# Seven feed-forward pairs between the groups of the input norm, and an attention bias that reads one SBUF tensor

## The chip, the cores and the metric

One core of a Trainium2 chip. The metric is the device time of one execution, in microseconds (us). The kernel before took 154.49 us, the median of three runs (154.23 to 155.99). Engines are named as the profile names them: PE is TensorE, DVE VectorE, ACT ScalarE, POOL GpSimd, SP SyncE, whose queue issues nearly all DMAs.

## The reference

`x` has 4 batches of 1024 tokens of 128 channels, 32 tiles of 128 tokens in all. It is normalised per token, and attention and a feed-forward part both start from that:

```python
xn = layernorm(x)
# attention: combined weights, batch norm over all tokens, causal softmax, two projections
xa = xn @ (W_attn + (A @ B).reshape(...)).T
xa = (xa - mean) * rsqrt(var + EPS) * gamma + beta        # mean and var over all 4096 tokens
q, k, v = split(xa)
y = softmax(causal(q @ k.T / sqrt(128))) @ v
y = (y @ W_proj.T) @ (W_proj + (pA @ pB).reshape(...)).T
# feed-forward: ternary weights, width 512
h = gelu(xn @ absmean(W_fc).T)
f = layernorm(h, ln_w, ln_b) @ absmean(W_proj_ffn).T
out = x + y + f
```

## The kernel before

Every engine runs a list of instructions written out by hand, and semaphores join the lists. Nothing is reordered, so what stands behind a waiting instruction on its engine waits too.

**Input norm.** Eight groups of four tiles (`ln_norm(g)`, 0 to 7). DVE takes the statistics (`ln_block`, L590 and L593), POOL raises them to the power -0.5 and makes the offset (`ln_r` L314, `ln_nb` L316), ACT normalises three (from group 5 on two) tiles of a group (L425) and POOL the rest (L323). PE transposes the four tiles and adds up their Gram matrix (`ln_products`, L790 and L793), ACT and DVE copy the transposes out as a high and a low half (`x_hi` L430, `x_low` L567). Blocks 4 and 5 of the statistics each serve two groups, so that POOL takes the power of eight columns at once.

**Feed-forward.** Sixteen pairs of tiles. PE: up products (`ffn_up`, L822 and L823). ACT: two gelus (L439) and the high half (`g_high`, L447). DVE: statistics (`f_stats`). POOL: the low half (`split_low`, L348). SP: two DMA transposes (L274), high and low. PE five steps later: `ffn_down` (L876 to L881). DVE: `ffn_finish` (L627), which needs POOL's `inverse_std` (L355 to L357), one for four pairs. `W_PF` and the layer norm's weights give `w_centred` and its halves `w_hi` and `w_lo`.

**Batch norm.** From the Gram matrix and the combined weights DVE gets sums (`norm_sums`), POOL makes nine small operations of them (L384 to L393, `bn_w`), ACT scales weights (L499, L500), PE folds them (`folded_weights`, L909 to L914), DVE and PE take their maxima (`weight_maxima`, L676 to L679; `maxima_across`, L921; `weight_scales`), ACT and DVE split them (`split_weights`, `weights_low`). Only then can a query group (`("qu", g)`, four tiles: L927 to L937) be computed.

**Attention.** 19 units of up to eight key tiles. PE: scores into one of three slots of two PSUM banks (L949 to L952). DVE: maxima (`row_max`, L724) and the bias of the exponential (`nbias`, L727). ACT: exponentials twice, once in half and once in full precision (L530). POOL: the low half. SP: two transposes. PE five steps later: values (L969 to L975). DVE: `finish` (L735, L740).

**The order.** `STREAM` lists what the engines go through after the norm: `ffn`, `qu` and `att` items. The slots of PSUM follow that list, an item taking the slot of the third before it. `E_BUFS` (4) lets ACT be at most four items ahead of POOL, `ET_BUFS` (6) bounds the transposes ahead of PE.

Of the kernel before, what the change touches and what calls it, by code (L numbers as in the profile page):

```python
# [7 lines left out]
ALU = mybir.AluOpType  # L8
# [3 lines left out]
P = 128  # L12
# [3 lines left out]
GT = 4  # L16
# [37 lines left out]
ACT_TILES = [3, 3, 3, 3, 3, 2, 2, 2]  # L54
# [4 lines left out]
STREAM = ([("ffn", k) for k in range(5, 12)]  # L59
          + [("qu", 0), ("ffn", 12), ("qu", 1), ("ffn", 13), ("qu", 2), ("ffn", 14), ("qu", 3), ("ffn", 15)]  # L60
          + [("att", 0), ("att", 1), ("att", 2), ("qu", 4), ("att", 3), ("att", 4), ("att", 5), ("qu", 5), ("att", 6), ("att", 7),
             ("att", 8), ("qu", 6), ("att", 9), ("att", 10), ("att", 11), ("qu", 7)]
# [13 lines left out]
def block_kernel(nc, x_d, w_d, lora_d, out_d):  # L76
    x_v = x_d.rearrange("b (n p) c -> p (b n) c", p=P)
    out_v = out_d.rearrange("b (n p) c -> p (b n) c", p=P)
    with ExitStack() as ctx:
# [73 lines left out]
        log_es = sb("log_es", [P, 2])  # L153
# [23 lines left out]
        pf32_done = sem("pf32_done")  # L177
# [115 lines left out]
        def _(pool):  # L293
# [7 lines left out]
            seq.mark(nc.gpsimd.memset(log_es[:], math.log(ES)))  # L301
# [4 lines left out]
            seq.mark(nc.gpsimd.memset(az[:], 0.0))  # L306
# [18 lines left out]

            ln_norm(0)
            ln_norm(1)
            ln_norm(2)
            ln_norm(3)
            seq.settle()  # L330

            pool.wait_ge(lora_in, 16)
            for m in range(3):
                spread = az[:, m, :].rearrange("r (i three) -> r i three", three=3)[:, :, m]
                nc.gpsimd.tensor_copy(spread, lora_sb[:, L_AT:L_AT + C]).then_inc(consts, 1)
            ln_norm(4)
            ln_norm(5)
# [28 lines left out]
            for k in range(NK):  # L366
# [3 lines left out]
                if k == 0:  # L370

                    pool.wait_ge(wq_pf_done, 1)
                    pool.wait_ge(lnw_done, 1)
                    nc.gpsimd.tensor_tensor(w_ln[:], wq_pf[:], lnw_s[:].unsqueeze(2).broadcast_to([P, HC, C]), ALU.mult).then_inc(wln_done, 1)
                if k == 2:

                    pool.wait_ge(wcentred_done, 1)
                    pool.wait_ge(whi_done, 1)
                    nc.gpsimd.tensor_tensor(w_lo[:], w_centred[:], w_hi[:], ALU.subtract).then_inc(wlo_done, 1)
                if k == 4:  # L380
# [25 lines left out]
        def _(act):  # L406
# [41 lines left out]

            ln_norm(0)
            ln_norm(1)  # L450
            x_hi(0)
            ln_norm(2)
            x_hi(1)
            weight_sum(0, W_FC, wfc_in)
            ln_norm(3)
            x_hi(2)
            weight_sum(1, W_PF, w_in)
            x_hi(3)
            ln_norm(4)
# [23 lines left out]
            act.wait_ge(wcentred_done, 1)
            nc.scalar.activation(w_hi[:], w_centred[:], ACT.Copy).then_inc(whi_done, 1)
            gelu(6)
            gelu(7)
            g_high(3)
# [53 lines left out]
            ffn_front(4)  # L541
            for kind, k in STREAM:
# [20 lines left out]
        def _(dve):  # L563
# [38 lines left out]
            def lnw_scales():  # L602
# [5 lines left out]
                nc.vector.tensor_tensor(lnw_s[:], lnw_c, ffn_scale[:, 1:2].broadcast_to([P, HC]), ALU.mult).then_inc(lnw_done, 1)  # L608
# [12 lines left out]
            def ffn_finish(m):  # L621
# [3 lines left out]
                for t in range(2):  # L625
# [24 lines left out]
            x_low(5)  # L650
            f_stats(1)
# [381 lines left out]
```

## Time and profile before

| | |
|---|---|
| median of three runs | 154.49 us (154.23 to 155.99) |
| profiled execution, its own time | 152.82 us |
| its span | 150.9 us |
| busy: PE, DVE, ACT, POOL | 125.5, 118.8, 110.8, 112.1 us |
| chain that ended last | PE 46%, DVE 19%, DMA 9%, ACT 8%, POOL 7%, issue 6% |
| PE's granted clock | 1.0 but for 8.4 to 11.8 us and the last 6 |

The span runs from the first instruction to the last, and all times of the trace are counted from its start. A stretch of the trace ends where a new kind of work begins on PE: up to 8.31 us data and constants arrive, then norm and feed-forward overlap, at 68.49 the first scores start and at 114.40 those of unit 12, after which no query group is left.

### The profile page before, as it was taken

How to read it: one execution, taken by the hardware profiler on the slowest of the kernel's cores; microseconds unless marked ns; L12 is line 12 of the kernel's file. 1: busy time of each engine (PE TensorE's matmuls, PEld its weight loads, DVE VectorE, ACT ScalarE, POOL GpSimd, SP SyncE). 2: the span in 40 equal slices, each digit the busy share in tenths (PEclk: the TensorE clock that was granted, in tenths of full speed). 3: DMA queues.
4: the chain of work that ended last, by engine and by line, in shares of the span. 5: the costliest groups of instructions: out<-in, count | busy, mean ns of one | idle time of the engine just before them, and what ended most of it. 6: DMA issues, size and time to landing. Idle time of an engine off the chain costs nothing.

```text
span 150.9 us, 3772 instructions
## 1 busy us (share of the span) xinstructions
PE 125.5 (83%) x1347; PEld 98.3 (65%) x1347; DVE 118.8 (79%) x346; ACT 110.8 (73%) x181; POOL 112.1 (74%) x109
## 2 busy tenths in 40 slices
PE   5579999949977999999999848968986699985612
PEld 5489766827865777777877637755765487864512
DVE  0899999397877799999778994995995898993311
ACT  3179898779998799997886769759649939973000
POOL 6488689949999999999997538777656785995000
PEclk9969999999999999999999999999999999999975
DMA  4993012896876999999999886994999899989767
GB/s 140 287 313 150 0 32 41 161 189 104 111 139 120 129 223 170 165 192 163 191 191 179 154 156 78 146 191 85 107 222 217 156 154 198 174 157 189 146 108 209
DMA packets 80706, 23.52 MB, mean 156 GB/s; under 512 B 72176, under 2 KB 80368, under 8 KB 80688
## 3 DMA queue, kind: packets, MB, share of 16 engines
q1 hardware_dynamic: 80608, 23.09, 86.9%
q8 instruction: 11, 0.18, 0.5%
q10 hardware_dynamic: 80, 0.20, 0.4%
q14 instruction: 7, 0.06, 0.1%
HBM read 3.35 MB, written 2.10 MB: 36 GB/s over the span
## 4 chain that ended last, share of the span: by engine, by line
PE 46%; DVE 19%; DMA 9%; ACT 8%; POOL 7%; issue 6%; SPq 2%; ACTq 0%; POOLq 0%; DVEq 0%
DMA eT<-e_split 6%; DVE nmax L724 6%; DVE nbias L727 5%; PE banks L949 4%; PE banks L950 3%; PE banks L951 3%; PE banks L876 3%; PE banks L822 3%; DMA x_sb<-x_dram 3%; PE banks L793 3%; PE banks L881 3%; PE banks L877 3%; PE banks L823 3%; POOL e_split L348 3%; PE banks L975 3%
## 5 line engine op out<-in xcount | busy, mean ns | idle before, releaser
L348 POOL TENSOR_TENSOR e_split<-e,e_split 128x1024 f16<-128x1024 f32 (+1 forms) x35 | 72.4, 2081 | 16.9 <-ACT e L530 16.0
L530 ACT ACTIVATE e_split<-banks,nbias,amax 128x1024 f16<-128x1024 f32 (+7 forms) x32 | 25.4, 844 | 14.9 <-DVE nbias L727 14.9
L724 DVE TENSOR_REDUCE nmax<-banks 128x1 f32<-128x1024 f32 (+7 forms) x32 | 22.9, 750 | 7.8 <-PE banks L952 7.7
L530 ACT ACTIVATE e<-banks,nbias,amax 128x1024 f32<-128x1024 f32 (+7 forms) x32 | 25.4, 851 | 0.0
L969 PE MATMUL banks<-u_hi,eT 128*128 128x129 f16 x144 | 20.0, 222 | 5.2 <-DMA eT<-e_split 3.3
L949 PE MATMUL banks<-xT_hi,qT_hi 128*128 128x512 f16 (+3 forms) x48 | 15.7, 327 | 8.1 <-ACT e L530 6.1
L615 DVE BATCH_NORM_STATS2 fst<-e 128x6 f32<-128x512 f32 x32 | 20.5, 681 | 2.1 <-ACT e L439 2.0
L970 PE MATMUL banks<-u_lo,eT 128*128 128x128 f16 x144 | 20.0, 221 | 0.0
L969 PEld LDWEIGHTS banks<-u_hi,eT 128*128 128x128 f16 x144 | 14.2, 99 | 6.6 <-issue 4.2
L727 DVE SCALAR_TENSOR_TENSOR nbias<-nmax,amax,log_es 128x2 f32<-128x2 f32 (+1 forms) x19 | 17.5, 920 | 0.7
L876 PE MATMUL banks<-w_hi,eT 128*128 128x128 f16 x128 | 17.7, 219 | 0.0
L877 PE MATMUL banks<-w_lo,eT 128*128 128x128 f16 x128 | 17.7, 219 | 0.0
L439 ACT ACTIVATE e<-banks 128x512 f32<-128x512 f32 x32 | 17.3, 595 | 0.5 <-PE banks L823 0.5
L447 ACT ACTIVATE e_split<-e 128x1024 f16<-128x1024 f32 x16 | 16.9, 1055 | 0.4
L950 PE MATMUL banks<-xT_lo,qT_hi 128*128 128x512 f16 (+3 forms) x48 | 15.6, 326 | 0.0
L951 PE MATMUL banks<-xT_hi,qT_lo 128*128 128x512 f16 (+3 forms) x48 | 15.4, 326 | 0.0
L975 PE MATMUL banks<-u_hi,eT 128*128 128x129 f16 x144 | 13.7, 223 | 1.6 <-DMA eT<-e_split 1.6
L970 PEld LDWEIGHTS banks<-u_lo,eT 128*128 128x128 f16 x144 | 14.2, 99 | 0.0
L876 PEld LDWEIGHTS banks<-w_hi,eT 128*128 128x128 f16 x128 | 12.5, 98 | 2.1 <-DVE x_sb L627 0.8
L822 PE MATMUL banks<-wq_fc,xT_hi 128*128 128x512 f16 x32 | 12.2, 381 | 1.9 <-ACT e L439 1.9
L877 PEld LDWEIGHTS banks<-w_lo,eT 128*128 128x128 f16 x128 | 12.5, 98 | 1.1
L425 ACT ACTIVATE xn_ring<-x_sb,ln_nb,ln_r 128x128 f32<-128x128 f32 x21 | 8.9, 485 | 5.3 <-POOL ln_nb L316 5.3
(159 smaller groups left out, 305.4 us busy)
## 6 DMA issues: line engine op xcount, KB each, us to landing
out_dram<-x_sb SPq DMA_DIRECT2D x6, 256.0 KB, 2.9
eT<-e_split SPq DMA_TRANSPOSE x70, 3.3
x_sb<-x_dram SPq DMA_DIRECT2D x4, 256.0 KB, 4.7
x_sb<-x_dram SPq DMA_DIRECT2D x2, 512.0 KB, 7.2
w_sb<-w_dram SPq DMA_DIRECT2D x1, 775.0 KB, 7.8
out_dram<-x_sb SPq DMA_DIRECT2D x2, 192.0 KB, 2.5
w_sb<-w_dram SPq DMA_DIRECT2D x1, 256.0 KB, 5.4
lora_sb<-lora_dram ACTq DMA_DIRECT2D x1, 192.0 KB, 4.5
```

The lines of the kernel that those rows point to most:

```text
L348: nc.gpsimd.tensor_tensor(e_split[:, buf, 1, 0:width(k)], e32[:, buf, 0:width(k)], e_split[:, buf, 0, 0:width(k)], ALU.subtract).then_inc( ...
L530: last = nc.scalar.activation(to[:, P * first:P * (first + i + 1)], scores_of(a, first, i + 1), ACT.Exp, bias=nbias[:, a % S_BUFS, s:s + 1 ...
L615: nc.vector.bn_stats(fst[:, n, :], e32[:, m % E_BUFS, H * t:H * (t + 1)]).then_inc(fst_done, 1)
L724: seq.mark(nc.vector.tensor_reduce(nmax[:, k % S_BUFS, s:s + 1], scores_of(k, first, i + 1), axis=AXX, op=ALU.max, negate=True))
L727: nc.vector.scalar_tensor_tensor(nbias[:, k % S_BUFS, 0:n], nmax[:, k % S_BUFS, 0:n], amax[:, 8:9], log_es[:, 0:n], ALU.mult, ALU.add).the ...
L876: mm(to, eT[:, buf, 0, HC * t + c, :], w_hi[:, c, :], start=(c == 0), stop=False)
L877: mm(to, eT[:, buf, 0, HC * t + c, :], w_lo[:, c, :], start=False, stop=False)
L949: mm(to, qT_hi[:, query], xT_hi[:, keys], start=opens, stop=False, skip_group_check=True)
L950: mm(to, qT_hi[:, query], xT_lo[:, keys], start=False, stop=False, skip_group_check=True)
L951: mm(to, qT_lo[:, query], xT_hi[:, keys], start=False, stop=hi < end, skip_group_check=True)
L969: mm(to, eT[:, buf, 0, first + j, :], u_hi[:, n, 0:SUM_COL], start=(j == 0), stop=False)
L970: mm(to[:, 0:C], eT[:, buf, 0, first + j, :], u_lo[:, n, :], start=False, stop=False)
```

## The change

1. **Loads.** `W_FC` is loaded second, right behind the first block of `x`, and the other weights third from last, ahead of the two large blocks of `x`.
2. **Norm and pairs.** The pairs 0 to 6 stand between the groups of the norm on every engine (before, 0 to 3 with 4 behind them, and the first one after group 3). Their up products, gelus, high halves, statistics and low halves come one pair per group. ACT normalises three tiles of each group. `ffn_down(0)` and `(1)` come before the stream, which begins with pair 7.
3. **Batch norm.** POOL's small operations follow pair 7 (before, pair 4), the fold comes at pair 10 (before 8), the maxima at 11 (9), the split at 12 (10).
4. **Queries.** Two query groups come before the first attention unit, six behind it (before, four and four).
5. **LoRA.** The copies that spread one LoRA matrix go from POOL to ACT.
6. **DVE.** `nbias` is made by one TENSOR_SCALAR per segment from `nmax`, a pointer scalar and a constant, without the tensor `log_es`; `m_diag` reads an identity that PE puts into PSUM; `lnw_s` is made column by column.

```diff
-ACT_TILES = [3, 3, 3, 3, 3, 2, 2, 2]
+ACT_TILES = [3] * NG
-STREAM = ([("ffn", k) for k in range(5, 12)]
-          + [("qu", 0), ("ffn", 12), ("qu", 1), ("ffn", 13), ("qu", 2), ("ffn", 14), ("qu", 3), ("ffn", 15)]
+LN_PAIRS = 7
+STREAM = ([("ffn", k) for k in range(LN_PAIRS, 14)]
+          + [("qu", 0), ("ffn", 14), ("qu", 1), ("ffn", 15)]
...
             for k, (first, end) in enumerate(LN_BLOCKS):
-                if k == 4:
+                sp.dma_start(x_sb[:, first:end, :], x_v[:, first:end, :]).then_inc(x_in[k], 16)
+                if k == 0:
                     sp.dma_start(w_sb[:, W_FC:W_PF], w_d[:, W_FC:W_PF]).then_inc(wfc_in, 16)
-                sp.dma_start(x_sb[:, first:end, :], x_v[:, first:end, :]).then_inc(x_in[k], 16)
-            sp.dma_start(w_sb[:, W_PF:], w_d[:, W_PF:]).then_inc(w_in, 16)
+                if k == 3:
+                    sp.dma_start(w_sb[:, W_PF:], w_d[:, W_PF:]).then_inc(w_in, 16)
...
+            def lora_spread():
+
+                act.wait_ge(lora_in, 16)
+                act.wait_ge(consts, 4)
+                for m in range(3):
+                    spread = az[:, m, :].rearrange("r (i three) -> r i three", three=3)[:, :, m]
+                    last = nc.scalar.activation(spread, lora_sb[:, L_AT:L_AT + C], ACT.Copy)
+                last.then_inc(az_done, 1)
...
             ln_block(0)
-            ln_block(1)
-            ln_block(2)
-            ln_block(3)
-            x_low(0)
-            ln_block(4, (1,))
             threshold(0)
             quantise(0, w_sb[:, W_FC:W_FC + H], wq_fc[:]).then_inc(wq_fc_done, 1)
+            ln_block(1)
+            x_low(0)
+            ln_block(2)
+            f_stats(0)
+            ln_block(3)
+            x_low(1)
...
-                nc.vector.tensor_tensor(m_diag[:], ident[:].unsqueeze(1).broadcast_to([P, 2, P]),
-                                        amax[:, 0:2].unsqueeze(2).broadcast_to([P, 2, P]), ALU.mult).then_inc(m_spread, 1)
+                for j in range(2):
+                    last = nc.vector.tensor_scalar(m_diag[:, j, :], banks[:, 4, 2 * P:3 * P], amax[:, j:j + 1], None, ALU.mult)
+                last.then_inc(m_spread, 1)
...
-                nc.vector.scalar_tensor_tensor(nbias[:, k % S_BUFS, 0:n], nmax[:, k % S_BUFS, 0:n], amax[:, 8:9], log_es[:, 0:n],
-                                               ALU.mult, ALU.add).then_inc(nb_done, 1)
+                for s in range(n):
+                    last = nc.vector.tensor_scalar(nbias[:, k % S_BUFS, s:s + 1], nmax[:, k % S_BUFS, s:s + 1], amax[:, 8:9], math.log(ES),
+                                                   ALU.mult, ALU.add)
+                last.then_inc(nb_done, 1)
```

**ACT in the norm, before**, from the third group on (`xn_ring` is a normalised tile, `xT_hi` the copied transposes, `abs_junk` a weight sum, `e` a gelu, `e_split` a pair's high half):

```order
L425 ACTIVATE xn_ring<-x_sb,ln_nb,ln_r 128x128 x3
L430 ACTIVATE xT_hi<-banks 128x512
L417 ACTIVATE abs_junk,wabs<-w_sb 128x512
L425 ACTIVATE xn_ring<-x_sb,ln_nb,ln_r 128x128 x3
L430 ACTIVATE xT_hi<-banks 128x512
L417 ACTIVATE abs_junk,wabs<-w_sb 128x512
L430 ACTIVATE xT_hi<-banks 128x512
L425 ACTIVATE xn_ring<-x_sb,ln_nb,ln_r 128x128 x3
L439 ACTIVATE e<-banks 128x512 x2
```

**And now**, from the first group on:

```order
L432 ACTIVATE xn_ring<-x_sb,ln_nb,ln_r 128x128 x3
L437 ACTIVATE xT_hi<-banks 128x512
L446 ACTIVATE e<-banks 128x512 x2
L432 ACTIVATE xn_ring<-x_sb,ln_nb,ln_r 128x128 x3
L454 ACTIVATE e_split<-e 128x1024
L437 ACTIVATE xT_hi<-banks 128x512
L446 ACTIVATE e<-banks 128x512 x2
L424 ACTIVATE abs_junk,wabs<-w_sb 128x512
L432 ACTIVATE xn_ring<-x_sb,ln_nb,ln_r 128x128 x3
L454 ACTIVATE e_split<-e 128x1024
```

Before, the first gelus stand behind five groups; now two gelus stand behind every group, and the next group's tiles behind those.

**POOL in the norm**, the difference from the third group on (`ln_r` and `ln_nb` serve the next one or two groups, `e_split` is a pair's low half, `az` the LoRA spread, `w_ln` the layer norm's weights):

```order
+L335 TENSOR_TENSOR e_split<-e,e_split 128x1024
 L314 TENSOR_TENSOR ln_r<-ln_arg,neg_half 128x4
 L316 TENSOR_TENSOR ln_nb<-ln_nmean,ln_r 128x4
 L323 TENSOR_SCALAR xn_ring<-x_sb,ln_r,ln_nb 128x128
-L335 COPY az<-lora_sb 64x128 x3
+L335 TENSOR_TENSOR e_split<-e,e_split 128x1024 x2
 L314 TENSOR_TENSOR ln_r<-ln_arg,neg_half 128x8
 L316 TENSOR_TENSOR ln_nb<-ln_nmean,ln_r 128x8
-L323 TENSOR_SCALAR xn_ring<-x_sb,ln_r,ln_nb 128x128 x3
+L323 TENSOR_SCALAR xn_ring<-x_sb,ln_r,ln_nb 128x128 x2
```

Three subtractions now stand ahead of the power for groups 4 and 5, the third of them that of pair 2.

## Rows read from the trace of the kernel before

**Rows 1.** Windows: stretch, its length, busy PE, PEld, DVE, ACT, POOL (instructions), PEclk, DMA, GB/s.

```profile
8.31:38.82 30.51, 28.46 (x209) 22.42 (x210) 26.61 (x106) 26.85 (x55) 24.95 (x33) 0.94 0.57 116
38.82:68.49 29.67, 28.05 (x334) 21.44 (x331) 26.07 (x78) 27.35 (x48) 28.72 (x28) 1.00 0.98 162
68.49:114.40 45.91, 39.16 (x469) 30.03 (x466) 39.60 (x82) 34.23 (x48) 33.00 (x20) 1.00 1.02 155
114.40:150.90 36.50, 25.71 (x323) 20.51 (x323) 22.63 (x59) 19.57 (x28) 20.73 (x12) 0.92 0.88 170
```

**Rows 2.** Waits: total us, times, longest; whole span, then 68.49 to 114.40.

```profile
ACT e_split L530 <- DVE nbias L727: 14.9, 10, 2.3
ACT e_split L530 <- DVE nbias L727: 11.6, 7, 2.3
```

**Rows 3.** Timeline of PE: start, us, instruction, count, idle before.

```profile
8.31 1.05 PE L790 MATMUL banks<-ident,xn_ring 128*128 128x128 f32 x4 [2.63 <-ACT xn_ring L425]
10.87 1.05 PE L790 MATMUL banks<-ident,xn_ring 128*128 128x128 f32 x4
21.11 0.60 PE L790 MATMUL banks<-ident,xn_ring 128*128 128x128 f32 x4
22.53 0.91 PE L835 MATMUL banks<-az,lora_sb 64*128 64x384 f32 x2
36.62 0.38 PE L822 MATMUL banks<-wq_fc,xT_hi 128*128 128x512 f16 x1
38.82 0.38 PE L822 MATMUL banks<-wq_fc,xT_hi 128*128 128x512 f16 x1
39.04 0.38 PE L823 MATMUL banks<-wq_fc,xT_lo 128*128 128x512 f16 x1
46.11 0.38 PE L822 MATMUL banks<-wq_fc,xT_hi 128*128 128x512 f16 x1
64.97 0.38 PE L927 MATMUL banks<-xT_hi,m_hi 128*128 128x512 f16 x1
66.28 0.38 PE L822 MATMUL banks<-wq_fc,xT_hi 128*128 128x512 f16 x1
```

**Rows 4.** Timeline of ACT.

```profile
13.06 1.26 ACT L425 ACTIVATE xn_ring<-x_sb,ln_nb,ln_r 128x128 f32<-128x128 f32 x3
46.74 1.09 ACT L439 ACTIVATE e<-banks 128x512 f32<-128x512 f32 x2 [0.52 <-PE banks L823]
47.86 1.06 ACT L447 ACTIVATE e_split<-e 128x1024 f16<-128x1024 f32 x1
```

**Rows 5.** Timeline of POOL.

```profile
36.29 1.66 POOL L356 TENSOR_TENSOR f_r<-f_arg,neg_half 128x8 f32<-128x8 f32 x1
38.33 2.13 POOL L348 TENSOR_TENSOR e_split<-e,e_split 128x1024 f16<-128x1024 f32 x1
40.42 0.19 POOL L384 TENSOR_TENSOR bn<-bn 128x3 f32<-128x3 f32 x1
43.39 6.49 POOL L348 TENSOR_TENSOR e_split<-e,e_split 128x1024 f16<-128x1024 f32 x3
```

**Rows 6.** Timelines of POOL and DVE, and the source line L627.

```profile
80.83 2.13 POOL L348 TENSOR_TENSOR e_split<-e,e_split 128x1024 f16<-128x1024 f32 x1 [0.89 <-ACT e L530]
80.94 2.03 DVE L727 SCALAR_TENSOR_TENSOR nbias<-nmax,amax,log_es 128x2 f32<-128x2 f32 x1
23.13 2.13 POOL L348 TENSOR_TENSOR e_split<-e,e_split 128x1024 f16<-128x1024 f32 x1
23.45 0.15 DVE L606 TENSOR_SCALAR ffn_scale<-lnw_abs 128x1 f32<-128x1 f32 x1
L627 DVE SCALAR_TENSOR_TENSOR x_sb<-banks,f_rs,x_sb x32: 330/341/354, 38.8 to 88.3; 128x128 f32<-128x128 f32 x32
```

**Rows 7.** Timeline of SP's queue.

```profile
129.69 12.04 SPq L274 DMA_TRANSPOSE eT<-e_split  x8
142.45 3.67 SPq L274 DMA_TRANSPOSE eT<-e_split  x2
```

More of the change, by code:

```diff
@@ L364, in bias_add, with weights_ln, weights_low @@
                                         ALU.add).then_inc(badd_done, 1)
-            for k in range(NK):
+            def weights_ln():
+                pool.wait_ge(wq_pf_done, 1)
+                pool.wait_ge(lnw_done, 1)
+                nc.gpsimd.tensor_tensor(w_ln[:], wq_pf[:], lnw_s[:].unsqueeze(2).broadcast_to([P, HC, C]), ALU.mult).then_inc(wln_done, 1)
+            def weights_low():
+                pool.wait_ge(wcentred_done, 1)
+                pool.wait_ge(whi_done, 1)
+                nc.gpsimd.tensor_tensor(w_lo[:], w_centred[:], w_hi[:], ALU.subtract).then_inc(wlo_done, 1)
+            ln_norm(0)
+            ln_norm(1)
+            ln_norm(2)
+            seq.settle()
+            split_low(0)
+            ln_norm(3)
+            split_low(1)
+            split_low(2)
+            ln_norm(4)
+            weights_ln()
+            split_low(3)
+            ln_norm(5)
+            inverse_std(0)
+            split_low(4)
+            weights_low()
+            split_low(5)
+            split_low(6)
+            for k in range(LN_PAIRS, NK):
                 split_low(k)
@@ L369, in _ @@
                     inverse_std(k // 4)
[L370 to L380, printed above, removed]
+                if k == 7:
                     pool.wait_ge(w_in, 16)
@@ L447, in g_high @@
                 nc.scalar.activation(e_split[:, m % E_BUFS, 0, :], e32[:, m % E_BUFS, :], ACT.Copy).then_inc(ehi_done, 1)
+            def lora_spread():
[5 more added lines that the diff above has]
+                last.then_inc(az_done, 1)
+            lora_spread()
+            weight_sum(0, W_FC, wfc_in)
             ln_norm(0)
-            ln_norm(1)
             x_hi(0)
[L452 to L459, printed above, removed]
             gelu(0)
             gelu(1)
+            ln_norm(1)
+            g_high(0)
+            x_hi(1)
+            gelu(2)
+            gelu(3)
+            weight_sum(1, W_PF, w_in)
+            ln_norm(2)
+            g_high(1)
+            x_hi(2)
+            gelu(4)
+            gelu(5)
+            ln_norm(3)
+            g_high(2)
+            x_hi(3)
+            gelu(6)
+            gelu(7)
+            ln_norm(4)
+            g_high(3)
             x_hi(4)
             ln_norm(5)
-            g_high(0)
-            gelu(2)
-            gelu(3)
             x_hi(5)
+            gelu(8)
+            gelu(9)
             ln_norm(6)
-            g_high(1)
-            gelu(4)
-            gelu(5)
+            g_high(4)
             x_hi(6)
+            act.wait_ge(wcentred_done, 1)
+            nc.scalar.activation(w_hi[:], w_centred[:], ACT.Copy).then_inc(whi_done, 1)
+            gelu(10)
+            gelu(11)
             ln_norm(7)
-            g_high(2)
+            g_high(5)
             act.wait_ge(prep_mm, 2)
@@ L478, in _ @@
             x_hi(7)
+            gelu(12)
+            gelu(13)
             act.wait_ge(gram_done, NG)
             nc.scalar.activation(gram[:], banks[:, 7, 0:C + 1], ACT.Copy).then_inc(gram_cp, 1)
[L483 to L487, printed above, removed]
+            g_high(6)
             def combined_weights():
@@ L607, in lnw_scales @@
                 seq.link(nc.vector.reciprocal(ffn_scale[:, 1:2], ffn_scale[:, 0:1]))
-                nc.vector.tensor_tensor(lnw_s[:], lnw_c, ffn_scale[:, 1:2].broadcast_to([P, HC]), ALU.mult).then_inc(lnw_done, 1)
+                for c in range(HC):
+                    last = nc.vector.tensor_scalar(lnw_s[:, c:c + 1], lnw_c[:, c:c + 1], ffn_scale[:, 1:2], None, ALU.mult)
+                last.then_inc(lnw_done, 1)
             def f_stats(m):
@@ L882, in ffn_down @@
                 last.then_inc(used_done, 1)
+            weight_total(0)
+            ln_products(0)
+            pe.wait_ge(wq_fc_done, 1)
+            ffn_up(0, 1)
+            ln_products(1)
+            ffn_up(2, 3)
+            weight_total(1)
+            ln_products(2)
+            ffn_up(4, 5)
+            pe.wait_ge(lnw_spread, 1)
+            mm(banks[:, 2, 0:P], ones[:], lnw_diag[:], start=True, stop=True).then_inc(lnw_all, 1)
+            ln_products(3)
+            ffn_up(6, 7)
+            pe.wait_ge(az_done, 1)
+            lora_product(0)
+            ln_products(4)
+            lora_product(1)
+            ln_products(5)
+            ffn_up(8, 9)
+            lora_product(2)
             pe.wait_ge(wln_done, 1)
```

137 lines of the change are left out of this document (58 added, 79 removed).

## The prediction

> **What bounds the kernel now.** I first read a table of four stretches, cut where TensorE (PE) starts something that both kernels contain [rows 1]: the first norm group's transposes (8.31), the up products of pair 7 (38.82), the scores of attention unit 0 (68.49) and the scores of unit 12 (114.40). PE is busy 28.46 of 30.51, 28.05 of 29.67, 39.16 of 45.91 and 25.71 of 36.50 us. So up to 68.49 it idles 3.7 us in 60 and is the bound, with ScalarE (ACT) at 88 to 92% behind it; in attention it idles 6.75 us before unit 12 and 10.8 us after. The waits [rows 2] say why: between 68.49 and 114.40 ACT waits 11.6 us for `nbias`, and PE in turn waits for the score slots that ACT frees. I therefore count PE's own time as fixed work and ask where its idle time goes.
>
> Next the timelines. A PE round of the norm is 1.42 us from the transposes to the next step (21.11 to 22.53); four up matmuls of 0.22 are 0.88 (38.82, 39.04); one pair up and down is 2.20 (36.62 to 38.82); one query group is 1.31 (64.97 to 66.28) [rows 3]. On ACT three norm tiles take 1.26, two gelus 1.09, `g_high` 1.06, and the first gelu starts 0.63 after its up product (46.11, 46.74) [rows 3, 4]. GpSimd (POOL): 1.66 for the power of eight columns, 2.13 for one `split_low`, 2.04 for `inverse_std` from its power on (36.29 to 38.33), some 2.4 with the small operation ahead of that, 3.0 for the batch norm's small chain (40.42 to 43.39) [rows 5].
>
> **The bias.** [rows 6] show the hold. The bias at 80.94 takes 2.03 us and ends at 82.97, a hundredth after the subtraction that POOL began at 80.83 (82.96). It reads two SBUF tensors, `nmax` and `log_es`. At 23.45 a TENSOR_SCALAR of one SBUF column takes 0.15 us although POOL runs the same subtraction from 23.13 to 25.26; and 32 operations of L627, with one SBUF tensor, one PSUM tensor and a pointer scalar, all take 330 to 354 ns. The new bias is of this second kind, 0.15 us each, one or two per unit.
>
> **The front: norm and pairs 0 to 6, 8.31 to 38.82.** PE's work here is the same set in both kernels, 28.46 us. Its order is not. Now each group's products are followed by a pair whose gelus ACT must run before it normalises the next group, and PE cannot go on without that group. The round is a chain through two engines: 1.26 (norm) + 1.42 (PE) + 0.63 (up to gelu) + 1.0 (gelus) = 4.3 us, while PE has 1.42 + 0.88 = 2.3 us of work in it. ACT's `g_high` and `x_hi` fit inside PE's part. Before, two to three groups of norm ran ahead and covered this. Idle of PE, round by round:
> - Group 0 to 1: `wq_fc` and `x_low(0)` come before the up product, so group 1 is normalised after gelus 0 and 1: 0.63 + 1.09 + 1.26 = 3.0 us after the up product starts, of which PE works about 1.1. Idle 1.9.
> - Groups 1 to 3: two rounds at 2.0, and the weight sum on ACT, 0.6, less PE's small total, 0.3. Idle 4.3.
> - Group 4: POOL runs `split_low(2)` (2.13) and then the power (1.66) and `ln_nb` (some 0.2) for groups 4 and 5, and it can start only when `g_high(2)` has ended, 1.0 after the round began. So `ln_nb` is there at 5.0 us of the round, where ACT would be ready for it at 3.1: 1.9 more. With 2.0 for the round, less a LoRA product (0.9, at 22.53): idle 3.1.
> - Groups 5 to 7 have LoRA products, the weight column sums and the two combined weights between them: 0.4, 0.3, 1.2, and 0.8 up to `ffn_down(0)`.
> Sum 12.0 against 2.05 before: pair 7 starts 9.9 us later, near 48.8. Hiding all of it would leave 2.05, the lower bound; the upper is in the rivals. Loading `W_FC` second moves x's second block back by one 256 KB transfer, which VectorE does not notice, since it quantises meanwhile. The LoRA spread (ACT, three small copies) fits before the first norm. POOL loses three norm tiles and those copies, about 2 us, from time in which it now waits. `lnw_s` as four column operations, and `m_diag` from PSUM as two, save at most 1.3 and 0.4 us on VectorE, neither on the chain.
>
> **Pair 7 to the first scores.** Two query groups fewer: 2 x 1.31 = 2.6 us less. The folded weights wait for POOL: from 48.8 the gelus and `g_high(7)` end near 51.5, then 2.13 + 2.4 + 3.0 give 59.0 and the two scaled weights 59.6; PE has done four pairs (8.8) by 57.6. Idle 2.1, and 0.5 at the maxima: 2.6 against 1.62, so +1.0. The identity matmul into PSUM is under 0.2. First scores: 9.9 - 2.6 + 1.0 = **+8.3**.
>
> **Units 0 to 12.** The two query groups come back (+2.6). With a bias of 0.15 to 0.3 us ACT's exponentials start when the maxima are there; following the three slots, each is free before PE asks, as a unit costs PE about 2.8 us, and ACT not more. Of 6.75 us idle I leave 1.25: -5.5. Scores of unit 12: **+5.4**.
>
> **Unit 12 to the end.** Here SyncE's queue is behind: from 129.69 to 146.12 ten transposes and one store, 16.4 us without a pause [rows 7]. Fourteen transposes and two stores at that pace are 23.1 us, and 4.8 us follow. That and some 4.5 us (estimate: scores 1.4, maxima and bias 1.6, the first half's exponentials 1.3) from the scores to the first transpose make 32.4, the least. The waits for `nbias` left here are 14.9 - 11.6 = 3.3 us [rows 2], and 0.5 of VectorE's queue: 36.5 becomes 32.7, **-3.8**.
>
> Sum: 8.3 - 2.9 - 3.8 = **+1.6 us**. The profiled execution has a span of 150.9 and a time of 152.82; mine would be 152.5 and 154.4. The median shown is 154.49, 1.7 above the profiled one; the difference laid on the median gives **156.1**.
>
> **The rivals.**
> 1. *The front hides its round trips* (faster). If ACT's own work sets the round and not the chain (three tiles, two gelus and `g_high` are 3.3 us by their starts, `x_hi` about half one more, 3.7 in all), and POOL's place before group 4 does not bind, then 5 x 0.6 + 1.9 = 4.9 us of the front are not lost: 151.2. For it: ACT idles only 3.7 us of 30.51 before [rows 1]. Against: there it had norm groups ahead, which the new order takes away.
> 2. *TensorE's clock falls in the front* (slower). After idling 2.63 us at 8.31, PE ran at 1.2 GHz (granted 0.5): the same group took 2.56 us (8.31 to 10.87) and 1.42 at 2.4 GHz later [rows 3]. My sum has idle stretches of 2.0 to 3.1 us, three or four of them. A round at the low clock costs 1.14 more for the group and 0.4 up to the first gelu, all of it on the chain: with three of them 1.6 + 4.6 = +6.2, 160.7. It decides from two such rounds on (+4.7). Against: the granted clock stayed 1.0 through the 1.93 us idle near 30 and the 6.75 us in attention [rows 1].
> 3. *The new bias waits too.* If a TENSOR_SCALAR of SBUF columns is held by POOL's subtraction as the old form is, attention's 5.5 and 3.3 us are not won: 156.1 + 8.8 = 164.9. The row at 23.45, 0.15 us inside such a subtraction, speaks against it [rows 6]. The Trainium skill (SBUF — State Buffer, Who interferes with whom) lists tensor_scalar among the operations that can enter a two-port mode and then contend with GpSimd, and by that rule this rival is what would come; the trace does not bear it out at 23.45.
> 4. *Nothing but the bias counts*: the front costs only its 2.6 us of moved queries and the gains stand. That is rival 1 carried to its bound, 148 and below; I hold it unlikely.
>
> **How the numbers follow.** The sum 0.44, rival 1 0.24, rival 2 0.20, rival 3 0.05, rival 4 0.07. A measurement of this kernel tells about 2% (3.1 us) from no change: faster is under 151.4, slower over 157.6. The sum's own range is 152.5 to 159.5 (the front's idle 12 +- 2.5 us, attention's remainder 0.5 to 3): 0.36 within, 0.08 slower. Rival 1, 148.5 to 153: 0.16 faster, 0.08 within. Rival 2, 156.5 to 162: 0.17 slower, 0.03 within. Rival 3 slower, rival 4 faster. Faster 0.23, within 0.47, slower 0.30. The range that leaves out 0.2 is 149.0 to 160.5.
>
> **What would show it.** In the changed profile: the up products of pair 7 near 49 and the scores of unit 0 near 77 (front right); PE waiting for `xn_ring` or a gelu a dozen times with 1 to 3 us each, and for `ln_nb` before group 4; granted clock 1.0 from 12 on (rival 2 if lower); every bias at 0.15 to 0.2 us and ACT's wait for it under 3 us in all (rival 3 if not); PE idle under 2 us between unit 0 and 12; SyncE unbroken over the last 20 us. If pair 7 starts before 44, my chain is wrong and the kernel is faster.

## The result and the profile after

The changed kernel takes **159.6 us** (median of four runs, 159.01 to 161.13), the kernel before beside it 154.4 (153.14 to 155.99). The ratio is **1.038, 95% interval 1.027 to 1.050**: slower. The profiled execution has a time of 159.01 and a span of 157.1; before 152.82 and 150.9. (The kernel before has two levels, 151 to 153.6 and 154 to 158; ratios here compare undisturbed runs alone, so they are not quotients of the medians given beside them.)

The four stretches of [rows 1], cut at the same events (length, then busy PE, PEld, DVE, ACT, POOL, granted clock, DMA share, GB/s):

```profile
8.07:52.44 44.37, 34.24 (x207) 24.54 (x208) 30.47 (x119) 29.17 (x58) 29.67 (x29) 0.85 0.50 107
52.44:80.92 28.48, 25.44 (x306) 19.90 (x303) 22.85 (x76) 22.89 (x41) 24.16 (x25) 1.00 0.89 137
80.92:123.47 42.55, 41.09 (x499) 31.95 (x496) 33.32 (x92) 36.24 (x51) 32.39 (x20) 1.00 0.98 163
123.47:157.12 33.65, 24.94 (x326) 19.99 (x323) 19.69 (x67) 19.86 (x28) 20.11 (x12) 0.97 0.95 182
```

Against [rows 1]: the front is 13.9 us longer, the three others are 1.2, 3.4 and 2.9 us shorter. The front alone makes the kernel slower, and in two ways: PE idles 10.1 us there instead of 2.05, and it is *busy* 34.24 us instead of 28.46 with the same work, at a granted clock of 0.85 instead of 0.94. The same front, cut where the granted clock changes:

```profile
8.07:18.70 10.63, 6.92 (x34) 4.66 (x34) 9.85 (x45) 7.01 (x15) 6.78 (x10) 0.84 0.66 175
18.70:22.10 3.40, 3.15 (x14) 2.82 (x15) 2.73 (x12) 1.74 (x3) 2.50 (x2) 0.51 0.67 126
22.10:32.30 10.20, 5.45 (x35) 3.71 (x34) 9.21 (x48) 7.28 (x14) 6.11 (x8) 1.00 0.44 83
32.30:39.10 6.80, 6.80 (x22) 4.04 (x22) 1.83 (x3) 2.71 (x7) 6.46 (x7) 0.50 0.41 77
39.10:52.44 13.34, 11.91 (x107) 9.31 (x107) 6.86 (x17) 10.42 (x22) 7.83 (x5) 1.00 0.42 80
```

The first of these stretches holds a fall at 8.4 us that the kernel before has too. Beyond it 10.2 us run at 1.2 GHz, and PE is busy in nearly all of them. What comes before the two new falls is in PE's timeline (start, us, instruction, count, and in brackets its idle time before and who ended it):

```profile
14.04 0.66 PE L832 MATMUL banks<-ident,xn_ring 128*128 128x128 f32 x4 [1.84 <-ACT xn_ring L432]
17.80 0.38 PE L878 MATMUL banks<-wabs,ones 128*128 128x1 f32 x2 [1.35 <-ACT abs_junk L424]
18.95 1.11 PE L832 MATMUL banks<-ident,xn_ring 128*128 128x128 f32 x4 [0.77 <-ACT xn_ring L432]
24.73 0.66 PE L832 MATMUL banks<-ident,xn_ring 128*128 128x128 f32 x4 [1.66 <-ACT xn_ring L432]
31.07 0.66 PE L832 MATMUL banks<-ident,xn_ring 128*128 128x128 f32 x4 [3.08 <-ACT xn_ring L432]
34.30 1.11 PE L832 MATMUL banks<-ident,xn_ring 128*128 128x128 f32 x4
36.93 0.63 PE L864 MATMUL banks<-wq_fc,xT_hi 128*128 128x512 f16 x1
```

PE waits in every round for the tiles that ACT normalises (`xn_ring`), as predicted; the four transposes take 0.66 at 2.4 GHz and 1.11 at 1.2 GHz. The idle 1.84, 1.35 and 0.77 stand ahead of the fall at 18.7, 1.66 and 3.08 ahead of the one at 32.3.

On ACT and POOL the stall of group 4 is where the prediction put it:

```profile
29.76 1.26 ACT L432 ACTIVATE xn_ring<-x_sb,ln_nb,ln_r 128x128 f32<-128x128 f32 x3 [1.92 <-POOL ln_nb L316]
25.70 2.13 POOL L335 TENSOR_TENSOR e_split<-e,e_split 128x1024 f16<-128x1024 f32 x1 [3.59 <-ACT e_split L454]
27.79 1.64 POOL L314 TENSOR_TENSOR ln_r<-ln_arg,neg_half 128x8 f32<-128x8 f32 x1
```

And the bias (DVE's groups by form; timelines of DVE and POOL; ACT's wait for it in the whole span, total, times, longest):

```profile
L769 DVE TENSOR_SCALAR nbias<-nmax,amax 128x1 f32<-128x1 f32 x32 | 5.6, 210 | 0.7
91.20 0.34 DVE L769 TENSOR_SCALAR nbias<-nmax,amax 128x1 f32<-128x1 f32 x2
91.17 2.13 POOL L335 TENSOR_TENSOR e_split<-e,e_split 128x1024 f16<-128x1024 f32 x1 [1.28 <-ACT e L554]
ACT e_split L554 <- DVE nbias L769: 7.8, 10, 1.3
```

The pair at 91.20 ends 1.8 us before the subtraction beside it does; the old form at 80.94 ended with it [rows 6]. ACT's wait fell from 14.9 [rows 2] to 7.8 us, not to under 3.

### The profile page after: what moved, and what is told of

It reads as the page before. It is cut to its first block, busy times and chain, and to the rows that moved or that the text cites. A ratio compares the mean times of both kernels' runs of the same rounds, so it can differ in the third digit from the quotient of the medians.

```text
span 157.1 us, 3793 instructions
## 1 busy us (share of the span) xinstructions
PE 130.2 (83%) x1349; PEld 100.6 (64%) x1349; DVE 109.0 (69%) x363; ACT 112.2 (71%) x187; POOL 110.3 (70%) x102
## 4 chain that ended last, share of the span: by engine, by line
PE 51%; ACT 13%; DVE 11%; POOL 9%; DMA 7%; issue 6%; SPq 1%; ACTq 0%; POOLq 0%
DMA eT<-e_split 5%; POOL e_split L335 4%; PE banks L994 4%; PE banks L835 4%; ACT xn_ring L432 4%; PE banks L995 4%; PE banks L996 4%; PE banks L894 3%; PE banks L898 3%; PE banks L893 3%; DVE nmax L765 3%; PE banks L1020 3%; ACT e L446 3%; PE banks L864 2%; PE banks L865 2%
## 5 line engine op out<-in xcount | busy, mean ns | idle before, releaser
L1014 PE MATMUL banks<-u_hi,eT 128*128 128x129 f16 x144 | 19.6, 220 | 2.5 <-DMA eT<-e_split 1.8
L1020 PE MATMUL banks<-u_hi,eT 128*128 128x129 f16 x144 | 13.4, 221 | 1.7 <-DMA eT<-e_split 1.7
L832 PE MATMUL banks<-ident,xn_ring 128*128 128x128 f32 x32 | 6.3, 328 | 9.7 <-ACT xn_ring L432 9.7
L864 PE MATMUL banks<-wq_fc,xT_hi 128*128 128x512 f16 x32 | 13.3, 416 | 0.0
L865 PE MATMUL banks<-wq_fc,xT_lo 128*128 128x512 f16 x32 | 12.9, 404 | 0.0
```

Of the source, the lines that this page charges most:

```text
L1014: mm(to, eT[:, buf, 0, first + j, :], u_hi[:, n, 0:SUM_COL], start=(j == 0), stop=False)
```

## The experiments

Theory A is the prediction's sum with its second rival: the bias gains some 9 us in attention, the front's round trips cost some 10 us, and the clock that falls because of them some 4.5 more. The rivals: the bias is worth little and the order gains in attention (B), or the front is lost in waits alone and the clock is incidental.

**1. The new bias alone, on the kernel before.**

```diff
-nc.vector.scalar_tensor_tensor(nbias[..., 0:n], nmax[..., 0:n], amax[:, 8:9], log_es[:, 0:n], ALU.mult, ALU.add)
+for s in range(n):
+    nc.vector.tensor_scalar(nbias[..., s:s + 1], nmax[..., s:s + 1], amax[:, 8:9], math.log(ES), ALU.mult, ALU.add)
```

> The kernel before with the new bias alone (one TENSOR_SCALAR per segment). Theory A (the bias was held by POOL's subtraction, and ACT's wait for it set the pace of attention): ACT's 14.9 us of waits for nbias fall to 6 or less, every bias takes 0.15 to 0.25 us, the time falls by 5 to 9 us, to 146 to 149. Theory B (SyncE's queue and PE hold attention anyway and the waits only change their name): less than 2 us.

Measured 145.96 us (144.59 to 148.48), ratio 0.953 (0.932 to 0.975). Its four stretches:

```profile
8.30:40.28 31.98, 30.05 (x209) 23.63 (x210) 27.07 (x106) 27.79 (x57) 26.51 (x34) 0.89 0.62 123
40.28:68.35 28.07, 27.82 (x334) 21.48 (x332) 25.10 (x75) 26.13 (x46) 27.12 (x27) 1.00 0.97 157
68.35:106.82 38.47, 38.47 (x468) 30.03 (x466) 31.66 (x91) 34.19 (x48) 32.97 (x21) 1.00 1.12 175
106.82:143.30 36.48, 25.71 (x326) 20.52 (x323) 19.01 (x63) 19.70 (x28) 20.69 (x12) 0.94 0.99 182
```

Between unit 0 and 12 PE has no idle time left: 45.91 us became 38.47. The last stretch is as long as before. One line of the change, alone, makes the kernel faster.

I ran the same kernel once more later:

> The kernel before with the new bias alone, once more, beside the one-operation form: its ratio to before was 0.953 with an interval from 0.93 to 0.975. Expected again 145 to 148; if it comes over 150, the strong gain of the first measurement was chance.

147.6 us (143.78 to 147.64), before 154.34 beside it. The gain stands.

**2. The changed kernel with the old bias.** The same edit backwards.

> The changed kernel with the old bias (two SBUF tensors, one instruction per unit). Theory A: the bias's gain in attention returns as a loss: 159.6 + 5 to 9 = 165 to 169, biases of up to 2.1 us. Theory B: within 2 us of 159.6.

Measured 173.28 us (172.48 to 174.43), ratio 1.136 (1.119 to 1.153): 13.7 us more than the changed kernel, more than either expectation. The front is that of the changed kernel. The loss is in attention:

```profile
81.29:131.92 50.63, 44.76 (x498) 33.73 (x495) 39.80 (x80) 36.31 (x51) 31.73 (x19) 0.93 0.77 138
131.92:172.05 40.13, 27.24 (x323) 21.38 (x323) 26.30 (x65) 19.85 (x28) 20.75 (x12) 0.89 0.72 149
ACT e_split L556 <- DVE nbias L770: 22.1, 13, 3.5
```

Here ACT waits 22.1 us for the bias (14.9 before). Against the changed kernel's two stretches PE idles 18.8 instead of 10.2 us, and is busy 72.0 instead of 66.0 with the same work, as the clock falls in them too (0.93 and 0.89). So the order makes the held bias dearer, and the two parts of the change can't be added: everything but the bias raises the ratio from 1 to 1.136 with the old bias, and from 0.953 to 1.038 with the new.

**3. The changed kernel, with PE kept busy in the front.** 31 matmuls of the identity with itself, which nothing reads, in PE's pauses of the first four rounds. They change no result and add no wait.

```diff
+def filler(n):
+    for _ in range(n):
+        mm(banks[:, 4, 3 * C:4 * C], ident[:], ident[:], start=True, stop=True)
 ffn_up(0, 1)
+filler(6)
 ln_products(1)
 ffn_up(2, 3)
+filler(4)
 weight_total(1)
+filler(3)
 ln_products(2)
 ffn_up(4, 5)
...
+filler(7)
 ln_products(3)
 ffn_up(6, 7)
+filler(11)
```

> The changed kernel with 31 matmuls without use (identity times identity, into free columns of PSUM bank 4) on PE where it idles in the norm: behind the up products of pairs 0 to 3. Theory A (rival 2: a quarter of the loss in the front is PE at 1.2 GHz in the three stretches that the trace shows): granted clock 1.0 from 12 us on, pair 7 starts 2 to 4 us earlier than at 52.4, time 156 to 158. Theory B (the round trips through ACT cover the slow clock too): granted clock 1.0, but less than 1 us won, or a loss where a matmul without use is in the way.

Measured 156.94 us (155.74 to 158.48), ratio 1.025 (1.003 to 1.048). Its front, and its filler alone:

```profile
8.27:47.94 39.67, 35.30 (x270) 27.91 (x271) 32.50 (x119) 28.94 (x58) 29.91 (x29) 1.00 0.59 116
8.27:47.94 39.67, 7.81 (x62) 7.55 (x62) 1.00 0.59 116
```

At a granted clock of 1.00 throughout, pair 7 starts at 47.94 instead of 52.44: the clock cost the changed kernel 4.5 us, more than the 2 to 4 expected. The fall at 8.4, which the kernel before has too, is part of that: group 1 starts at 13.44 instead of 14.04, ahead of either new fall. So 0.6 us are that fall's and 3.9 the two new ones'. And of these 39.67 us, 35.30 - 7.81 = 27.5 are real work, so 12.2 us are PE's pauses, filled or not. The prediction's sum for them, at 2.4 GHz, was 12.0. Of the 4.5 us, 1.4 are given back in the last stretch (35.01 us against 33.65), where PE runs at 1.2 GHz from 143.3.

**4. The kernel before with the new bias and the new stream.** Only the query groups move as the change has them; the norm, its pairs, the fold, the maxima and the split stay where they were.

```diff
-STREAM = ([("ffn", k) for k in range(5, 12)]
-          + [("qu", 0), ("ffn", 12), ("qu", 1), ("ffn", 13), ("qu", 2), ("ffn", 14), ("qu", 3), ("ffn", 15)]
+STREAM = ([("ffn", k) for k in range(5, 14)]
+          + [("qu", 0), ("ffn", 14), ("qu", 1), ("ffn", 15)]
+          + [("att", 0), ("qu", 2), ("att", 1), ("att", 2), ("qu", 3), ("att", 3), ...
```

> The kernel before with the new bias and the new order of the stream behind the norm (two query groups ahead of attention, six in it), the front, the fold and the splits as before. Theory A (the moved queries fill idle time of PE in attention): 0 to 2.6 us below the kernel with the bias alone, since PE's 2.6 us of queries leave the saturated stretch and PE idles little in attention once the bias is quick. Theory B (once the bias is quick PE is the bound everywhere): the same time within 1 us.

Measured 147.35 us (147.15 to 147.75), ratio 0.966 (0.951 to 0.980), beside 145.96 for the bias alone:

```profile
8.41:38.72 30.31, 28.23 (x210) 22.23 (x211) 26.14 (x103) 26.72 (x55) 24.82 (x33) 0.95 0.59 115
38.72:68.15 29.43, 25.99 (x303) 19.36 (x301) 23.32 (x74) 25.22 (x44) 28.48 (x28) 1.00 0.96 161
68.15:110.70 42.55, 41.09 (x495) 31.96 (x496) 33.94 (x93) 35.69 (x51) 33.89 (x21) 1.00 1.04 171
```

The later queries gain nothing, where up to 2.6 us were expected. They take some 2 us of PE's work out of the stretch before the first scores, and yet that stays 29.4 us long; in the stretch behind, which then is PE-bound, they are 2.6 us more (41.09 instead of 38.47 busy). The first stretch stays long because POOL sets its length, with 28.48 us of work in 29.43. POOL's last `f_rs` ahead of the first scores, and DVE's last `qT_lo`, which stands behind the operations that need it, come at the same time here (first two rows) as with the bias alone (last two), whatever PE has to do:

```profile
63.15 0.32 POOL L357 TENSOR_SCALAR f_rs<-f_r,ffn_scale 128x8 f32<-128x8 f32 x1
67.26 0.74 DVE L709 SCALAR_TENSOR_TENSOR qT_lo<-banks,amax,qT_hi 128x512 f16<-128x512 f32 x1
63.11 0.31 POOL L357 TENSOR_SCALAR f_rs<-f_r,ffn_scale 128x8 f32<-128x8 f32 x1
67.23 0.74 DVE L709 SCALAR_TENSOR_TENSOR qT_lo<-banks,amax,qT_hi 128x512 f16<-128x512 f32 x1
```

By the medians the new stream costs 1.4 us with the old front, but the two intervals overlap, so that this is not clear of the spread. What is left of the change, the front with its loads, the later fold and split and the small operations, costs the other 12.3 (147.35 to 159.6); the loads and the small operations were not tried by themselves.

**5. Two of the front's waits, each taken away alone, and all three mends together.** POOL's power for groups 4 and 5 goes ahead of the low half of pair 2:

```diff
+ln_norm(4)
 split_low(2)
-ln_norm(4)
```

> The changed kernel with one exchange on GpSimd: the power and offset for groups 4 and 5 ahead of the low half of pair 2. Theory A (the prediction's step 'Group 4': GpSimd's subtraction ahead of the power costs the round 1.9 us; the changed kernel's trace shows ScalarE waiting 1.76 to 1.9 us there): ScalarE's wait for ln_nb before group 4 goes, pair 7 starts 1 to 2.5 us earlier than 52.4, and one stretch at 1.2 GHz (32.3) may go too or start elsewhere; time 1 to 3 us less than 159.6, so a ratio of 1.02 to 1.03 to the kernel before. Theory B (the round's length is set by the clock and the chain through ScalarE, and the late low half of pair 2 only moves the loss): pair 7 within 0.5 us of 52.4, ratio 1.03 to 1.045.

157.93 us (157.36 to 158.14), ratio 1.020 (1.012 to 1.028). Pair 7 starts at 48.88, 3.6 us earlier, more than the 1.9 of the stall: the long fall at 32.3 is gone too, with the 3.08 us pause ahead of it. Part of it is given back: the clock falls at 61.2, behind the fold's pause of 2.57 us, and the first scores are 2.4 us earlier.

POOL's nine batch norm operations go ahead of the low half of pair 7:

```diff
 for k in range(LN_PAIRS, NK):
+    if k == 7:
+        ...                          # the nine operations on bn
     split_low(k)
```

> The changed kernel with GpSimd's nine small batch-norm operations ahead of the low half of pair 7 instead of behind it and the power. Theory A (the prediction's step 'The folded weights wait for POOL'): the fold's idle time on TensorE (2.61 us at 64.0) goes and the first scores come 2 to 2.6 us earlier against pair 7; ratio to before 1.02 to 1.03. Theory B: the gain is given back by the later low half of pair 7 and the later power (waits for f_rs or a transpose of pair 7), or later in attention, where TensorE then waits for SyncE's queue: ratio 1.035 or more.

157.25 us (156.6 to 157.56), ratio 1.015 (1.005 to 1.025). From pair 7 to the first scores it is 26.70 instead of 28.48 us: 1.8 of the 2.6 us at the fold. PE's next pause is the one for `m_diag`:

```profile
66.02 0.70 PE L966 MATMUL banks<-m_diag,ones 128*128 128x256 f32 x2 [1.35 <-DVE m_diag L720]
```

Both, with the filler of experiment 3:

> The changed kernel with three mends at once: idle matmuls that keep TensorE at 2.4 GHz in the front, GpSimd's power ahead of the low half of pair 2, and its batch-norm operations ahead of the low half of pair 7. If the three costs named (clock about 4.5 us in the front, group 4's stall 1 to 2, the fold's stall 2 to 2.6) add up: 159.6 - 8 = 151 to 153, ratio 0.98 to 0.99, so still slower than the new bias alone (145.96), by what is left of the round trips. If the costs overlap or are given back at the end, 154 to 157. No theory of mine gives under 149.

154.78 us (154.32 to 155.25), ratio 1.019 (1.015 to 1.022), above the 151 to 153 expected: the parts overlap. Pair 7 starts at 49.30, later than with the filler alone, for two reasons. Here the clock falls at 8.1, much as in the kernel before. And ahead of group 4 the exchange gains little: POOL now waits 3.67 us for `ln_arg`, DVE's statistics, before it can start the power, and ACT still waits 1.60 us for `ln_nb` (2.06 in experiment 3, none in the first run of this experiment, where the slow clock gives DVE time):

```profile
26.09 1.64 POOL L314 TENSOR_TENSOR ln_r<-ln_arg,neg_half 128x8 f32<-128x8 f32 x1 [3.67 <-DVE ln_arg L620]
28.05 1.26 ACT L432 ACTIVATE xn_ring<-x_sb,ln_nb,ln_r 128x128 f32<-128x128 f32 x3 [1.60 <-POOL ln_nb L316]
```

Even so mended, the front (40.95 us) is 9.0 to 10.6 longer than those of experiments 1 and 4, with the norm ahead of the pairs. Mending single waits does not take the round trips through PE and ACT away.

**6. What frees the bias.** The prediction put the hold down to the second SBUF tensor. This kernel has one SBUF tensor, as in experiment 1, but one operation for both segments of a unit:

```diff
-for s in range(n):
-    nc.vector.tensor_scalar(nbias[..., s:s + 1], nmax[..., s:s + 1], amax[:, 8:9], math.log(ES), ALU.mult, ALU.add)
+nc.vector.tensor_scalar(nbias[..., 0:n], nmax[..., 0:n], amax[:, 8:9], math.log(ES), ALU.mult, ALU.add)
```

> The kernel before with the bias as one TENSOR_SCALAR over all segments of a unit (128x1 or 128x2) instead of one per segment. Theory A (what frees the bias is that only one SBUF tensor is read, whatever the width): rows of 128x2 at 0.15 to 0.25 us inside GpSimd's subtractions, time as with the new bias alone, 145 to 147.5. Theory B (only a single column escapes: the changed kernel's TENSOR_SCALARs of 128x8 and 128x128 f32 on SBUF took 0.60 and 1.07 us beside GpSimd): the 128x2 rows are held to the end of the subtraction, 1 to 2 us at most, and the time goes back towards 150 to 154.

Measured 153.39 us (150.09 to 155.25), ratio 0.986 (0.978 to 0.995), where one operation per segment had 0.953: some two thirds of the gain are gone. Its forms, two of its rows, and POOL beside them:

```profile
L727 DVE TENSOR_SCALAR nbias<-nmax,amax 128x2 f32<-128x2 f32 x13 | 14.4, 1107 | 0.5
L727 DVE TENSOR_SCALAR nbias<-nmax,amax 128x1 f32<-128x1 f32 x6 | 1.3, 215 | 0.2
80.49 2.04 DVE L727 TENSOR_SCALAR nbias<-nmax,amax 128x2 f32<-128x2 f32 x1
80.38 2.13 POOL L348 TENSOR_TENSOR e_split<-e,e_split 128x1024 f16<-128x1024 f32 x1 [0.89 <-ACT e L530]
89.39 0.23 DVE L727 TENSOR_SCALAR nbias<-nmax,amax 128x2 f32<-128x2 f32 x1
```

Two columns are held until the subtraction ends (80.49 + 2.04 = 82.53; 80.38 + 2.13 = 82.51), and take 0.23 us where POOL is idle; one column is not held: the pair at 91.20 of the changed kernel ran inside a subtraction. Theory B holds. The other half of the reason is in the kernel before, where the old form with one column, two SBUF tensors, at 105.30, inside a subtraction from 104.76 to 106.89, took 1.60:

```profile
105.30 1.60 DVE L727 SCALAR_TENSOR_TENSOR nbias<-nmax,amax,log_es 128x1 f32<-128x1 f32 x1
```

So both are needed, one tensor and one column. The Trainium skill has a rule that fits (VectorE: DVE Perf Modes, Mode 2×_2P — use both read ports for one tensor): one source and the destination in SBUF can be split in two halves, one for each port, where the outermost dimension longer than one is even, or odd and the same in both; a PSUM operand excludes it. That a single element, which has no such dimension, stays out of this mode is my reading of the rule. By another page of the Trainium skill (SBUF — State Buffer, Who interferes with whom) such an operation contends with GpSimd, and so does one with two SBUF inputs against a GpSimd operation that reads SBUF. The traces agree for GpSimd's subtractions, though not for its power (last section): 128x1 at 203 to 216 ns, 32 of 32; 128x2 at a mean of 1.1 us; L627 from PSUM never held [rows 6].

A probe of more widths, on the kernel with the new bias, three TENSOR_SCALARs behind each unit's bias that nothing reads:

```diff
+for at, wide in ((0, 8), (8, 64), (72, 128)):
+    nc.vector.tensor_scalar(probe[:, k, at:at + wide], ident[:, 0:wide], amax[:, 8:9], math.log(ES), ALU.mult, ALU.add)
```

> The kernel before with the new bias, and behind each unit's bias three TENSOR_SCALARs that nothing reads, 128x8, 128x64 and 128x128 f32 from SBUF to SBUF: a probe of which width GpSimd's subtraction holds back. Its time is that of extra work on VectorE and says nothing else. Theory A (a TENSOR_SCALAR of more than one column is held until the subtraction ends, as the 1.07 us row at 16.23 of the changed kernel suggests): many of the 19 rows of each width take 0.5 to 2 us where a subtraction runs, and 0.1 to 0.3 where none does. Theory B (the 1.07 us came from elsewhere): all 19 rows of each width lie within 0.1 us of each other, near 0.17, 0.2 and 0.3.

```profile
72.01 0.57 DVE L733 TENSOR_SCALAR probe<-ident,amax 128x8 f32<-128x8 f32 x3
74.59 5.51 DVE L733 TENSOR_SCALAR probe<-ident,amax 128x8 f32<-128x8 f32 x3
82.10 0.57 DVE L733 TENSOR_SCALAR probe<-ident,amax 128x8 f32<-128x8 f32 x3
72.33 1.78 POOL L357 TENSOR_TENSOR f_r<-f_arg,neg_half 128x8 f32<-128x8 f32 x1
74.58 2.13 POOL L349 TENSOR_TENSOR e_split<-e,e_split 128x1024 f16<-128x1024 f32 x1
76.67 1.26 POOL L364 TENSOR_TENSOR x_sb<-x_sb,bias 128x512 f32<-128x512 f32 x1
77.89 2.12 POOL L349 TENSOR_TENSOR e_split<-e,e_split 128x1024 f16<-128x1024 f32 x1
```

(A row joins the three widths.) Theory A: the three from 74.59 wait out three POOL operations one after the other, to 80.10. Where POOL is idle, at 82.10, the three together take 0.57, the same as at 72.01, as the power starts.

**7. The new bias alone, with filler in the front.** The experiments point to the kernel before with the new bias; its own clock falls at 9.1 and 33.0, each time behind a pause (2.28 us before group 0, 1.93 before pair 4). Five more warm-up matmuls, eight ahead of pair 4:

```diff
-WARM_UP = 10
+WARM_UP = 15
...
 last.then_inc(wsum_done, 1)
+for _ in range(8):
+    mm(banks[:, 3, 3 * C:4 * C], ident[:], ident[:], start=True, stop=True)
 ffn_up(8, 9)
```

> The kernel before with the new bias alone, and 13 idle matmuls in TensorE's two longest pauses of the front (5 before group 0, 8 before pair 4), so that the granted clock does not fall there. Theory A (the stretches at 1.2 GHz from 9.1 and from 33.0 cost some 1.0 and 1.0 us): pair 7 starts near 38.5 instead of 40.3, time 144 to 145.5. Theory B (the front is bound by what ScalarE and GpSimd deliver, so that a slow clock in two short stretches costs nothing, or it is given back in the last stretch, where SyncE's queue sets the end): 145.5 to 147, no measurable difference to 145.96.

Measured **143.74 us** (142.81 to 143.99), ratio 0.928 (0.920 to 0.935): faster than both kernels, and some 2 us faster than the bias alone.

```profile
8.27:38.60 30.33, 29.01 (x226) 22.62 (x226) 26.23 (x104) 26.70 (x55) 24.88 (x33) 1.00 0.61 120
68.30:106.78 38.48, 38.48 (x469) 30.05 (x467) 31.68 (x91) 34.21 (x48) 33.01 (x21) 1.00 1.07 176
```

Pair 7 starts at 38.60, where theory A put it. Its next stretch is 29.70 us instead of 28.07, so at the first scores nothing is left of that (68.30, 68.35). POOL sets this stretch, as in experiment 4: from 33.6 on it has no pause in either kernel, and its last `f_rs` ahead of the scores comes at 63.07 and 63.11. The gain shows at the end, in a last stretch of 34.24 instead of 36.48 us. There the eight transposes that took 12.28 us on SyncE's queue take 11.23, and the last two 2.52 instead of 3.79. Why they are quicker stays open. Between the two profiled executions of the bias alone that stretch differs too (36.48 and 34.89), and one of its eight times (143.78) lies among the four of this kernel, which are all below 144. That the filler gains is likely; how much of the 2 us is its own I can't say.

## Why the prediction came out as it did

It said 156.1, range 149.0 to 160.5; measured 159.6, 3.5 more. In the trace the miss is 4.6 us (a span of 157.1, not 152.5); the medians hide 1.1 of it, as the changed kernel's lies 0.6 above its profiled time, where the prediction added 1.7. Start and end of the stretches against the kernel before:

| | predicted | measured |
|---|---|---|
| start of pair 7 | +9.9 | +13.6 |
| first scores | +8.3 | +12.4 |
| scores of unit 12 | +5.4 | +9.1 |
| end of the span | +1.6 | +6.2 |

- **The front.** The step that failed is "PE's work here is the same set in both kernels, 28.46 us". The set is the same; its time is not, 34.24 us. The pauses were sized rightly in their sum: 12.0 against the 12.2 of experiment 3 (10.1 in the changed kernel itself, since work that runs at 1.2 GHz fills part of them). That the sum fits so well is partly luck, as its last terms were too large (see below) and it lacked a pause of 0.71 us for `x_low(0)` ahead of the first up product, which experiment 3 shows at 10.53. What they do to the clock was left to rival 2, and rival 2 came: it priced three low-clock rounds at 4.6 us, and experiment 3 measures 4.5, of which 3.9 are new against the kernel before. I gave it 0.20, against it the 1.93 us pause near 30 that [rows 1] show without a fall. But in the kernel with the new bias alone the same pause of 1.93 us *was* followed by a fall, at 33.0, so one execution without a fall was weak evidence. With 12 us of pauses forecast in 40, the lower clock deserved more than 0.20.
- **Group 4** came as worked out: 1.9 us predicted, 1.92 in ACT's row. Its removal was worth 3.6 us in the front, as a fall of the clock went with it, and 1.7 in the end.
- **The other rounds**: group 0 to 1, 1.9 predicted and 1.84 measured; groups 1 to 3, 4.3 and 3.78 (1.35, 0.77, 1.66); group 4 in all 3.1 and 3.08; the rest 2.7 and 1.43.
- **Pair 7 to the first scores**: -1.6 predicted (-2.6 of queries, +1.0 of fold), -1.2 measured. The fold waited 2.61 us, for which the sum had 2.1. The -2.6 also took PE to be the bound of this stretch in the kernel before. It was POOL, which the prediction left out of its reading: 28.72 of 29.67 us in [rows 1], and the first scores come at 68.2 to 68.6 in the profiles of the kernel before and of experiments 1, 4 and 7, though pair 7 starts anywhere from 38.6 to 40.6. In the changed kernel POOL has only 24.16 us of work there, so this did not show in the number.
- **The bias** did what was forecast in size, rival 3 did not come, but the reason given was half of it. "It reads two SBUF tensors" is not what made the old one wait and the new one not: one tensor of two columns waits as well (experiment 6). The row I chose for the price, 0.15 us at 23.45 [rows 6], happened to have one column, as the change has. Had the change been made with one operation over both segments, the same argument would have missed by the whole gain.
- **Units 0 to 12**: -2.9 predicted (+2.6 of queries, -5.5 of bias), -3.4 measured; PE idles 1.46 us there, of 1.25 left in the sum. On the old order the bias gave 7.4 (experiment 1).
- **Unit 12 to the end**: -3.8 predicted, -2.9 measured, of 32.7 us forecast 33.65. SyncE's joined rows are unbroken to the end, as stated, but that is a weak sign, for such a row does not tell work from waits. One transpose has a median of 1.28 us, so ten are 12.8 of the 15.7 us in [rows 7], and of the queue's waits from 129.6 to 146.2 in the kernel before one line is for PE's values (total, times, longest):

```profile
SPq L274 <- PE banks L975: 3.7, 3, 2.3
```

So "without a pause" was read into those rows. In the changed kernel the last ten transposes and a store take 14.5 us, not 16.4, and the stretch is still longer than forecast; PE waited 1.39 us for `qT_lo` at 127.81, in front of the scores of a unit. What sets the end is not settled.
- **Rivals 1 and 4** did not come: pair 7 started at 52.4, not before 44. Experiment 4 shows what they took for granted, a front without round trips, and there the new bias and the new stream end at 147.35.

Of the 4.6 us that the trace is off, 3.7 arise in the front, about what the two new falls of the clock cost (3.9); the rest is small terms of both signs. The sum called for no clear change, and the kernel is slower: that hung on the clock. 159.6 lies just outside the sum's own range, 152.5 to 159.5, and within the stated one because of what rival 2 was given.

## What to carry to other kernels

Where a bound engine is given a chain of round trips, count its pauses, and then ask what they do to its clock: here 12 us of pauses cost some 4 us more by the work that ran at 1.2 GHz, and 31 matmuls that nothing reads brought it back in the front, and 2.7 us of it in the whole (159.6 to 156.94). Before work is moved out of a stretch, look at every engine in it: the stretch before the first scores was POOL's, and taking work from PE there gained nothing. Take the parts of a change apart before judging it: this one held a line worth some 7 us (ratio 0.953) and an order that cost some 13. And where a small operation on VectorE waits for GpSimd, look at its form, one tensor and one column or an operand in PSUM, not at its length.

## What the runs showed of the hardware

- A TENSOR_SCALAR from SBUF to SBUF waits for GpSimd's subtraction with 2 columns (2.04 us at 80.49) and does not with 1 (203 to 216 ns, 32 of 32). In the changed kernel this also hit a TENSOR_SCALAR of 128 columns, inside POOL's subtraction from 15.07 to 17.22; it took 0.29 before, at 19.50:

```profile
16.23 1.07 DVE L661 TENSOR_SCALAR lnw_diag<-ident,lnw_abs 128x128 f32<-128x128 f32 x1
```

- Not every operation of GpSimd holds VectorE. The 0.29 at 19.50 lies inside its power of eight columns (19.41 to 21.05). Inside the power before that one (14.36 to 16.00) lie a SCALAR_TENSOR_TENSOR with two SBUF tensors of 512 columns, 15.08 to 15.83, and the start and end of a TENSOR_SCALAR of 512 columns, 0.49 us at 14.56; neither waits for its end. Whether it is the kind of operation or its few elements was not tried.
- The same pause of TensorE, 1.93 us near 30, left the granted clock at 1.0 in the kernel before and was followed by 3.4 us at 1.2 GHz in the one with the new bias. The length of one pause alone did not tell whether the clock fell.
